# A batched attention and feed-forward kernel whose last four batches are ordered anew

## The diff under test

The order of work for batches 60 to 63 is written anew. Batch 60 goes through GpSimd's quantising of both tiles and the turning transfer, as all batches before it. Batch 61's step size is put earlier in ScalarE's queue and inverted by GpSimd ahead of batch 63's gain. Batches 61 and 62 have one tile quantised by GpSimd and the other by ScalarE; batch 63 by GpSimd and VectorE. TensorE's turns of 61 and 63 stand between products. ScalarE writes the outputs of 61 into the memory of hq and ahead of the copies of 62's turned tiles. The sums of 60 and 61 move from GpSimd to VectorE, and the wait for the accumulating stores from GpSimd to SyncE. The diff, with lines of context cut:

```diff
@@ -274,8 +274,8 @@
...
         last_qs = sem("last_qs")
-        first_quant = sem("first_quant")
         late_quant = sem("late_quant")
+        late_inv = sem("late_inv")
         last_quant = sem("last_quant")
...
@@ -324,7 +324,8 @@
...
         gn_floored = [a[:, :, 0:F + 1] for a in gn_rows]
-        late_gt = {NB - 4 + n: banks[:, 4 + 2 * (n % 2):6 + 2 * (n % 2), :] for n in range(4)}
+        late_gt = {NB - 3: pair_a, NB - 2: pair_b, NB - 1: pair_a}
+        late_res = hq[:, 0:2, :, :].rearrange("p r t n -> p (r t n)").bitcast(F32).rearrange("p (t n) -> p t n", t=T)
         b2n_p = banks[:, 0:T, :].rearrange("p t n -> p (t n)")
...
@@ -465,7 +466,7 @@
...
                 turn_bias(4, 0)
-                steps(sp, 2, NB - 2, FFN_L0, NB - 4, ffn, 4, {FFN_L0 - 1: scales_split})
+                steps(sp, 2, NB - 1, FFN_L0, NB - 4, ffn, 4, {FFN_L0 - 1: scales_split})
...
@@ -477,6 +478,8 @@
...
                     sp.wait_ge(x1_stored[r], NB * 4)
+                for r in range(4):
+                    sp.wait_ge(stored[r], NB * 4 - 16)
...
@@ -628,13 +631,10 @@
...
                         pool.wait_ge(w_out_done, 1)
-                    if isinstance(b, int) and b == NB - 2:
-                        pool.wait_ge(gt_ps, T)
-                    else:
-                        for t in range(T):
-                            after(pool, g_turned[r % 2][t], 8 * (b - r % 2))
+                    for t in range(T):
+                        after(pool, g_turned[r % 2][t], 8 * (b - r % 2))
                     out_scale(b, r)
-                    for t in range(1 if isinstance(b, int) and b == NB - 3 else T):
+                    for t in range(T):
                         quantise_rows(t, r, g_rq[:, r % 2, T + t:T + t + 1])
...
@@ -652,9 +652,31 @@
...
-                def last_scales():
-                    pool.wait_ge(gmx_done, NB - 1)
-                    pool.tensor_tensor(g_rq[:, 0, T:2 * T], g_vm[:, 0, T:2 * T], powers[:, T:2 * T], ALU.pow).then_inc(gr_done, 1)
+                def late_step(b, p):
+                    pool.wait_ge(gmx_done, b + 1)
+                    pool.tensor_tensor(g_rq[:, p, T:2 * T], g_vm[:, p, T:2 * T], powers[:, T:2 * T], ALU.pow).then_inc(late_inv, 1)
+
+                def last_ffn():
+                    b, r = NB - 3, 1
+                    late_step(b, 1)
+                    pool.wait_ge(late_inv, 1)
+                    pool.wait_ge(g_turned[1][0], 8 * (b - 1))
+                    quantise_rows(0, r, g_rq[:, 1, T:T + 1])
+                    gain_part(NB - 1, 0, 3)
+                    pool.wait_ge(g_affine, (NB - 2) * T)
+                    first_scales(NB - 1)
+                    gain_part(NB - 1, 1, 3)
+                    out_scale(b, r)
+                    store(NB - 7, 1)
+                    b, r = NB - 2, 2
+                    late_step(b, 0)
+                    pool.wait_ge(late_inv, 2)
+                    pool.wait_ge(g_turned[0][0], 8 * b)
+                    quantise_rows(0, r, g_rq[:, 0, T:T + 1])
+                    out_scale(b, r)
+                    pool.wait_ge(last_qs, 1)
+                    pool.wait_ge(gt_ps, 1)
+                    quantise_rows(0, 3, last_scale[:, 0:1])
...
@@ -712,18 +734,10 @@
...
-                steps(pool, 4, NB, FFN_L0, FFN_L1, ffn, 4, {4: lambda: split_scales(2), 5: first_parts_stored})
-                last_scales()
-                quantise_batch(NB - 2, 2)
+                steps(pool, 4, NB - 1, FFN_L0, FFN_L1, ffn, 4, {4: lambda: split_scales(2), 5: first_parts_stored})
+                last_ffn()
                 store(NB - 6, 2)
                 store(NB - 5, 3)
-                pool.wait_ge(last_quant, 1)
-                out_scale(NB - 1, 3)
-                for b, r in ((NB - 4, 0), (NB - 3, 1)):
-                    pool.wait_ge(out_done, b * T + T)
-                    pool.tensor_tensor(xr[:, r, :, :], xr[:, r, :, :], res[:, r, :, :], ALU.add).then_inc(late_sum, 1)
-                for r in range(4):
-                    pool.wait_ge(stored[r], NB * 4 - 16)
...
@@ -984,23 +998,30 @@
...
                 dve.wait_ge(last_qs, T)
-                dve.wait_ge(gt_ps, 2 * T)
+                dve.wait_ge(gt_ps, T)
                 dve.tensor_scalar(nq[:, 1, 1, :], gn[3][:, 1, :], last_scale[:, 1:2], HALF_ONE, ALU.mult, ALU.add).then_inc(last_quant, 1)
...
+                dve.wait_ge(gdq_done, NB - 1)
+                dve.wait_ge(out_done, (NB - 4) * T)
+                dve.tensor_scalar(g_dq[:, 3, :], g_max[:, 3, :], w_out[:, 0:1], None, ALU.mult).then_inc(gdq_done, 1)
                 dve.wait_ge(b2_done, NB)
+                for b, r, part_ in ((NB - 4, 0, res[:, 0, :, :]), (NB - 3, 1, late_res)):
+                    dve.wait_ge(x1_stored[r], NB * 4)
+                    dve.wait_ge(out_done, b * T + T)
+                    dve.tensor_tensor(xr[:, r, :, :], xr[:, r, :, :], part_, ALU.add).then_inc(late_sum, 1)
                 dve.wait_ge(x1_stored[2], NB * 4)
...
                     dve.wait_ge(y2_ps, (NB - 2) * T + t + 1)
-                    add_residual(NB - 2, t, 2, y2_first)
+                    add_residual(NB - 2, t, 2, y2_tiles)
                 dve.wait_ge(x1_stored[3], NB * 4)
...
                     dve.wait_ge(last_y, t + 1)
-                    add_residual(NB - 1, t, 3, y2_tiles)
+                    add_residual(NB - 1, t, 3, y2_first)
...
@@ -1159,11 +1180,10 @@
...
-                def gelus_turned(b):
-                    for t in range(T):
-                        act.wait_ge(gt_ps, (b - NB + 4) * T + t + 1)
-                        act.activation(g_t[:, b % 4, t, :, :].rearrange("p f n -> p (f n)").bitcast(F32),
-                                       late_gt[b][:, t, :], ACT.Copy).then_inc(gt_done, 1)
+                def gelu_turned(b, t):
+                    act.wait_ge(gt_ps, (b - NB + 3) * T + t + 1)
+                    act.activation(g_t[:, b % 4, t, :, :].rearrange("p f n -> p (f n)").bitcast(F32),
+                                   late_gt[b][:, t, :], ACT.Copy).then_inc(gt_done, 1)
...
@@ -1206,26 +1226,45 @@
...
                 ffn(3, 3)
-                steps(act, 4, NB, FFN_L0, FFN_L1, ffn, 4)
-                def residuals(b):
-                    for t in range(T):
-                        residual(b, t, b % 4)
-
-                residual(NB - 5, 1, 3)
-                gelus_turned(NB - 4)
-                act.wait_ge(gr_done, NB)
-                act.wait_ge(g_turned[1][1], 8 * (NB - 4))
-                act.activation(nq[:, 1, 1, :], gn[1][:, 1, :], ACT.Copy, scale=g_rq[:, 1, T + 1:T + 2], bias=HALF_ONE).then_inc(late_quant, 1)
-                residual(NB - 4, 0, 0)
-                step_size(NB - 2, 2)
-                residual(NB - 4, 1, 0)
-                gelus_turned(NB - 3)
-                residuals(NB - 3)
-                gelus_turned(NB - 2)
-                act.wait_ge(last_qs, 1)
-                act.wait_ge(gt_ps, 2 * T)
-                act.activation(nq[:, 1, 0, :], gn[3][:, 0, :], ACT.Copy, scale=last_scale[:, 0:1], bias=HALF_ONE).then_inc(first_quant, 1)
-                gelus_turned(NB - 1)
+                def late_quantise(b, t, p, r):
+                    act.wait_ge(late_inv, b - NB + 4)
+                    act.wait_ge(g_turned[p][t], 8 * (b - p))
+                    act.activation(nq[:, p, t, :], gn[r][:, t, :], ACT.Copy, scale=g_rq[:, p, T + t:T + t + 1],
+                                   bias=HALF_ONE).then_inc(late_quant, 1)
+
+                def late_residual(b, t):
+                    act.wait_ge(gdq_done, b + 1)
+                    act.wait_ge(y2_ps, b * T + t + 1)
+                    for r in range(2):
+                        act.wait_ge(turned[r], NB * 4)
+                    act.activation(late_res[:, t, :], y2_tiles[t], ACT.Copy, scale=g_dq[:, 1, t:t + 1]).then_inc(out_done, 1)
+
+                def last_ffn():
+                    j, p = NB - 1, 1
+                    gelu(j, 0, p)
+                    residual(NB - 6, 1, 2)
+                    deviation(j, 0, p)
+                    gelu(j, 1, p)
+                    residual(NB - 5, 0, 3)
+                    step_size(NB - 3, 1)
+                    deviation(j, 1, p)
+                    variance(j, p)
+                    residual(NB - 5, 1, 3)
+                    late_quantise(NB - 3, 1, 1, 1)
+                    gelu_turned(NB - 3, 0)
+                    residual(NB - 4, 0, 0)
+                    gelu_turned(NB - 3, 1)
+                    step_size(NB - 2, 2)
+                    residual(NB - 4, 1, 0)
+                    late_quantise(NB - 2, 1, 0, 2)
+                    late_residual(NB - 3, 0)
+                    late_residual(NB - 3, 1)
+                    for b in (NB - 2, NB - 1):
+                        for t in range(T):
+                            gelu_turned(b, t)
+
+                steps(act, 4, NB - 1, FFN_L0, FFN_L1, ffn, 4)
+                last_ffn()
                 for b, r in ((NB - 4, 0), (NB - 3, 1)):
...
@@ -1548,39 +1587,38 @@
...
```

(49 more changed lines are left out.)

## What the kernel has to compute

```python
x = x + xattn(layernorm(x), ctx_768, Wq, Wk, Wv, Wo, bo)          # 8 heads
def act_quant_fake(x):                                             # per row
    scale = 127.0 / clip(max(abs(x)), 1e-05)
    return clip(round(x * scale), -128.0, 127.0) / scale
def bitlinear(x, w, b):                                            # w: mean magnitude times -1, 0, 1
    return act_quant_fake(x) @ weight_quant_fake(w).T + b
h = layernorm(x, ln1_g, ln1_b)
h = bitlinear(h, w1, b1)                                           # 256 -> 1024
h = gelu(h)
h = layernorm(h, ln2_g, ln2_b)
h = bitlinear(h, w2, b2)                                           # 1024 -> 256
x = x + h
```

## The kernel as it stood

| what | value |
|---|---|
| median of 3 runs | 1009.27 us (1009.12 to 1010.27) |
| the profiled execution's own time | 1009.39 us |
| its span | 1007.7 us |
| PE (TensorE) busy | 925.2 us, 92% |
| DVE (VectorE) busy | 905.6 us, 90% |
| ACT (ScalarE) busy | 931.9 us, 92% |
| POOL (GpSimd) busy | 781.3 us, 78% |
| busy in 988.84 to 995.12: PE, DVE, ACT, POOL | 4.59, 6.18, 4.56, 5.30 us of 6.28 |
| busy in 995.12 to 1001.40: PE, DVE, ACT, POOL | 5.63, 4.38, 3.88, 5.35 us of 6.28 |

### Profiler output for the unedited kernel

One profiled execution on the slowest core, in us unless ns is written; L12 is line 12 of the kernel. 1 busy time (PEld: TensorE's weight loads), 2 busy tenths in 40 slices (PEclk: granted clock), 3 DMA queues, 4 the chain that ended last, 5 costly groups with the idle time before them and its releaser, 6 DMA issues.

```text
span 1007.7 us, 26189 instructions
## 1 busy us (share of the span) xinstructions
PE 925.2 (92%) x7538; PEld 569.5 (57%) x7571; DVE 905.6 (90%) x1193; ACT 931.9 (92%) x2642; POOL 781.3 (78%) x1188
## 2 busy tenths in 40 slices
PE   9999999999999999999999998888888888888886
PEld 7666666666666666666666543344444444444435
DVE  3688888888888888888888899999999999999997
ACT  5889999999999999999998799999999999999995
POOL 2467666777667666677767588999999999999996
PEclk9999999999999999999999979999999999999999
DMA  5879988777698777877696425888887878888884
GB/s 157 167 178 191 199 163 171 170 163 159 154 181 162 166 171 169 170 144 170 152 182 148 114 64 93 127 128 127 126 127 127 126 126 126 126 126 126 126 128 92
DMA packets 243888, 146.74 MB, mean 146 GB/s; under 512 B 183896, under 2 KB 201816, under 8 KB 243824
## 3 DMA queue, kind: packets, MB, share of 16 engines
q1 hardware_dynamic: 234176, 129.03, 62.9%
q0 software_dynamic: 8640, 15.73, 12.7%
q10 hardware_dynamic: 1008, 1.18, 0.3%
HBM read 71.36 MB, written 33.63 MB: 104 GB/s over the span
## 4 chain that ended last, share of the span: by engine, by line
PE 56%; POOL 21%; issue 14%; ACT 5%; DVE 3%; POOLq 1%; DMA 0%; ACTq 0%; DVEq 0%
PE banks L1462 11%; PE banks L1448 10%; POOL nq L624 8%; PE banks L1364 6%; PE banks L1419 6%; PE banks L1408 5%; POOL out L615 4%; PE banks L1439 4%; POOL g_rq L653 3%; POOL gn_high L642 3%; PE banks L1429 3%; PE banks L1397 2%; PE banks L1433 2%; POOL gn_low L642 2%; PE banks L1289 2%
## 5 line engine op out<-in xcount | busy, mean ns | idle before, releaser
L1289 PE MATMUL banks<-w_t,h_t 128*128 128x512 bf16 x472 | 125.6, 386 | 69.7 <-DVE gn_low L878 33.8
L792 DVE TRANSPOSE_TENSOR_REDUCE nm_part<-banks 128x64 f16<-128x2048 f32 x64 | 147.6, 2306 | 1.1 <-PE banks L1364 0.7
L1084 ACT ACTIVATE probs<-banks 120x512 f32<-120x512 f32 x256 | 132.2, 603 | 14.2 <-PE banks L1397 10.6
L1145 ACT ACTIVATE g_dev<-banks,g_sum 128x1024 bf16<-128x1024 f32 x128 | 143.9, 1124 | 0.0
L1139 ACT ACTIVATE banks<-banks,h_dq 128x1024 f32<-128x1024 f32 x128 | 140.2, 1095 | 2.2 <-PE banks L1294 2.0
L1322 PE MATMUL banks<-w_t,g_t 128*128 128x256 bf16 x1024 | 133.7, 274 | 2.4 <-ACT g_t L1165 2.4
L1462 PE MATMUL banks<-wo_sb,o_t 128*128 128x256 f32 x512 | 135.0, 399 | 0.7 <-DVE xr L798 0.2
L1322 PEld LDWEIGHTS banks<-w_t,g_t 128*128 128x128 f16 x1024 | 90.2, 98 | 62.4 <-issue 51.5
L1448 PE MATMUL banks<-xt,wq_c 128*128 128x256 f32 x512 | 121.5, 380 | 0.0
L1289 PEld LDWEIGHTS banks<-w_t,h_t 128*128 (+1 forms) x504 | 47.6, 98 | 120.4 <-issue 88.8
L1462 PEld LDWEIGHTS banks<-wo_sb,o_t 128*128 128x128 f32 x512 | 87.1, 190 | 36.4 <-ACT log_sum L1073 26.1
(11 more groups left out here) (177 smaller groups left out, 2515.4 us busy)
## 6 DMA issues: line engine op xcount, KB each, us to landing
x_in<-in_x SPq DMA_DIRECT2D x64, 256.0 KB, 4.8
xt<-in_x_t SPq DMA_DIRECT2D x64, 256.0 KB, 6.1
xr<-in_x SPq DMA_DIRECT2D x64, 256.0 KB, 6.4
out<-xr SPq DMA_DIRECT2D x64, 256.0 KB, 6.4
out<-h POOLq DMA_DIRECT2D x60, 256.0 KB, 5.0
ctx_t<-in_ctx_t SPq DMA_DIRECT2D x64, 128.0 KB, 5.3
r_bc<-r_rows SPq DMA_DIRECT2D x61, 128.0 KB, 4.9
w_raw<-in_w_t SPq DMA_DIRECT2D x8, 256.0 KB, 6.7
```

The source lines that it names most:

```text
L792: dve.tensor_reduce(nm_part[:, :, 0:C * RB], blocks_p, AX.X, ALU.max, negate=True, apply_transpose=True).then_inc(max_done, 1)
L1084: act.activation(probs[:, p, j, :, :], sc_p[0:KV, j, :, :], ACT.Exp, scale=SCALE).then_inc(probs_done, 1)
L1145: act.activation(g_dev[:, t, :], u_p[t], ACT.Square, scale=-float(F), bias=g_sum[:, p, t:t + 1], accum_out=g_ssq[:, p, t:t + 1]).then_inc( ...
L1289: pe.matmul(u_p[t][:, cols], h_t[:, b, t * C + c, :], w1_t[:, c, cols], start=(c == 0), stop=False, skip_group_check=True)
```

## A guess before measuring

The prediction took VectorE's unchanged chain to batch 63's last quantising, then TensorE's products and the last store, as the bound; TensorE ending 0.5 to 0.8 us earlier was summed to minus 0.5 us, 1008.8 us, range 1008.0 to 1009.7.

## Timing with the edit

About level: a run takes 0.26% less time than it did.

The changed kernel took 1007.49 us in the median of 12 runs, the kernel before 1010.27 us in the median of 12 runs beside it. The ratio is 0.9974, with a 95% interval of 0.9965 to 0.9982: 2.6 us faster (0.0026 x 1010.27), where 0.5 us was forecast. The profiled execution after took 1007.21 us and its span is 1005.5 us, against 1007.7 us before: 2.2 us less.

A forecast was written before the change was run, and what follows sets the result against it.

The forecast's parts named there:

- the end is set by the last product, VectorE's last instruction and the last store's landing: Last twenty microseconds: quantising, products and turns run to TensorE's end, then the last store takes 2.6 us to landing.
- they fit into its wait: End of the kernel, VectorE: the new sums of batches 60 and 61 fit into its wait; no time was given.
- the products end 0.5 to 0.8 us earlier through the new order: End of the kernel, TensorE: with 5.2 us of unchanged products and turns behind batch 62's, it ends 0.5 to 0.8 us earlier.
- The idle 0.33 us of TensorE ahead of the last products goes: TensorE before batch 63's last two products: the first tile's turn and copy move between 62's products, removing 0.33 us idle.
- The products of batch 62 were put at 996.7 us: TensorE near the end: by a count of the queues, batch 62's products start at about 996.7 instead of 997.06 us.
- The count had GpSimd invert batch 62's step size 0.2 us later: GpSimd near the end: it comes to batch 62's inverse some 0.2 us later, behind a store.
- this would be time gained: Whole kernel: the earlier end of TensorE counts in a sum of minus 0.5 us, a change of 0.05%.
- the last store keeps its 2.6 us to landing: Very end of the kernel: the last store takes 2.6 us to landing, unchanged.
- batch 60's transfers arrive in time: Before batch 60's products: by transfer, 3.2 us to landing, it is there at about 990.3 and wanted at 991.4 us.
- the late transfers that were feared: Batch 60's transfers land some 4 us late, holding up TensorE's queue; the kernel takes 1011.5 us; chance of slower 0.03.
- the rest of the kernel does not change: Everything before the last twenty microseconds: up to about 987 us of the 1007.7 us span nothing differs.

## Afterwards

### Why the prediction was wrong

The main cause of the measured gain is the move of GpSimd's last duties. In the kernel before, GpSimd waited for its accumulating stores at the end of its queue until 1002.3 us; a closing drain of 4.98 us followed, to 1007.5 us, and the span ended at 1007.7 us, while every store had landed and SyncE was through at 1005.1 us. With only that wait put back on GpSimd, the changed kernel lost its gain (ratio to the kernel before 0.9996 instead of 0.9974). With only that wait and the two last sums taken from GpSimd, the kernel before had all of it (0.9972). With only the wait taken from it, it had about half (0.9987), and with only the sums taken nothing that can be told (0.9994).

- **That the end is set by the last product, VectorE's last instruction and the last store's landing: wrong, and this is the step that failed.** The prediction ran its sum to the last store and stopped there. The last store before had landed by 1004.9 us, with 2.8 us of the span still to come, and nothing in the sum accounted for them. The timeline and the chain of waits both end at the last compute instruction, so neither could show the drain; the rows of the program's closing line could. The prediction did not mention the wait's move to SyncE, and of the sums on VectorE it said only that they fit into its wait, which they did: it put both at nothing. Together they are worth 2.2 to 2.3 us in the profiled executions. Counted from the start of VectorE's last scaling instruction, the kernel before ended at 12.6 us, at 12.7 us with only the sums moved, and at 10.4 us with both moved.
- **That the products end 0.5 to 0.8 us earlier through the new order: right in kind, too small.** Against VectorE's own progress they end 1.14 us earlier. The idle 0.33 us of TensorE ahead of the last products goes, as forecast. The products of batch 62 were put at 996.7 us instead of 997.06 us and start at 995.88 us. The count had GpSimd invert batch 62's step size 0.2 us later than before, but it does so 2.37 us ahead of VectorE's last scaling in both kernels (at 992.42 and 992.68 us). ScalarE writes batch 61's outputs from 994.22 to 995.04 us and copies batch 62's turned tiles 0.64 us after their turn has begun, as before (0.65 us), so the writing holds nothing up. After batch 62's products TensorE waits only for the last quantising, which starts at 997.75 us.
- **That this would be time gained: wrong.** The 1.1 us are given back while the stores are written. With wait and sums moved in both, SyncE's last wait ends 10.5 us after the start of VectorE's last scaling in the new order and 10.1 us after it in the old one. The ratios differ by 0.0002, with intervals of up to 0.0014 to either side.
- **That the last store keeps its 2.6 us to landing: wrong.** The 2.6 us are the median of a group of four; the last store itself took 1.8 us before. It took 2.8 us after, and the group 3.2 us, and its issue began 0.61 us behind its data instead of within 0.1 us. So both the term's base and its staying the same were wrong. The Trainium skill (DMA: Bandwidth & Descriptors, "Issuing engines are not separate DMA queues") says that transfers started by ScalarE, SyncE and GpSimd run on the same 16 DMA engines and interleave. The trace agrees: in the kernel after, with ScalarE's two stores of 256 KB, SyncE's four of 128 KB and at first GpSimd's last two of 256 KB under way, the engines are busy at a share of 0.94 to 1.09 from 1000 to 1004 us. Before, the share had fallen to 0.72 by 1003 to 1004 us, when the last store was under way. That this made the store slower was not tested.
- **That batch 60's transfers arrive in time: right.** Its products start at 989.47 and 990.90 us with no wait for a transfer in the rows, so the late transfers that were feared did not occur.
- **That the rest of the kernel does not change: right.** Up to VectorE's last scaling the two profiled executions differ by 0.26 us, and executions of the other kernels tried differ there by more than 3 us.

### What to carry to other kernels

Sum to the end of the span, not to the last product or store: put beside each other when each engine reaches the closing line of the program, and ask which arrives last and by how much. An engine whose closing is long, as GpSimd's with 5 us here, should get its last instruction and its last wait early; a wait that guards only the end of the program can stand on another engine's queue. And look at the busy share of the DMA engines under the last stores: here they were full for 4 us, and ending the arithmetic 1.1 us earlier brought no gain that could be told. Whether fewer bytes or earlier stores would have brought it was not tried.

### What the runs showed of the hardware

GpSimd's closing drain took 4.976 us to the nanosecond in three executions in which it stood behind a wait for landed stores, and ended 4.97 and 5.03 us after GpSimd's last instruction in two in which it did not. VectorE's took 0.52 us, ScalarE's 0.15 to 0.16 us, SyncE's 0.007 us, and the one on the queue of TensorE's weight loads 1.25 to 1.64 us. In the kernel after GpSimd's drain ended 7.0 us after GpSimd's last instruction, the issue of two accumulating stores (997.96 us); what the other 2 us are was not tested, and they cost nothing there, since SyncE is 0.3 us later. What the drain does in its 5 us stays open too.
